# Attention and FFN over four batches: weighing ahead of q's projection, output product ahead of the next values

## The chip, the core and the metric

The kernel runs on one core of a Trainium2 chip. The metric is device time in microseconds of one execution. TensorE (PE in the profile) does the matrix products, VectorE (DVE) and ScalarE (ACT) the elementwise work, GpSimd (POOL) some elementwise work and the accumulating DMAs, and SyncE (SP) issues the other DMAs.

## What is computed

Input is x (4 batches, 256 tokens, 256 channels), a side tensor k of the same shape, a conditioning vector and weights. In short:

```
def layer(x, k, cond):
    a = bi_wkv(r=x, k=k, v=k, w1, u1, cond)      # two decaying scans over the tokens, one each way
    q, kk, v = split(a @ w_qkv.T + b_qkv)        # 16 heads of 16 channels
    p = softmax(causal(q @ kk.T / 4))
    x = x + (p @ v) @ w_out.T + b_out
    c = bi_wkv(r=x, k=k, v=k, w2, u2, cond)
    h = silu(c @ tern(W_up).T) * (c @ tern(W_gate).T)
    return x + h @ tern(W_down).T

def bi_wkv(r, k, v, w, u, cond):
    # a_t = a_(t-1)*decay + exp(k_t)*v_t ; b_t = b_(t-1)*decay + exp(k_t) ; forward and backward
    num = a_fwd + a_bwd - exp(k)*v + exp(u + k)*v
    den = b_fwd + b_bwd - exp(k)   + exp(u + k)
    return sigmoid(r) * num / max(den, 1e-8) * (0.8 + 0.2*tf)
```

`tern` rounds a weight to -1, 0 or 1 times its mean magnitude. Only `sigmoid(r)` of the second bi_wkv depends on the attention; its scans do not.

## The kernel before

Channels lie on the 128 partitions in two tiles (CT), tokens on the free axis, so one batch's tensor is 128x512. The order of each engine's work is written out by hand as one program per engine, with counting semaphores between them. Each program has a loop over b, a turn. A turn interleaves the attention of batch b with the FFN of batch f = b - 1, and at its end begins batch b + 1. "Border 1" is the end of turn 1 and the start of turn 2; "border 2" is that of turns 2 and 3; "border 0", between turns 0 and 1, is in its own branch of the code.

What stands at a border, by function and line:

- PE: `weigh(b, j)` (L1128) multiplies the probabilities of step j (0 to 5) with the values and with ones, so `attn_ps[:, 0]` gets the heads and `attn_ps[:, 1]` the row sums. `queries_or_keys(b, side)` (L992) projects q (side 0, into `acc_ps`) or k (side 1, into `turn_ps`). `values(b)` (L1002) projects v into `wide[1]`. `project(f)` (L1218) is the output product. `scores` (L1076, L1081) makes the scores for the row maxima, `up_gate` (L1027) the FFN's two products from `x2_hi` and then `x2_lo`, the float16 halves of the FFN's input.
- ScalarE: `high_halves` (L404) writes the upper float16 halves of q or k, `row_reciprocals` (L429, L431) gives 1/row sum by Ln and Exp, `extra_exp` (L371) an exponential of the second bi_wkv, `copy_values` (L415) moves v out of PSUM, `tanh_x1` (L454) starts the sigmoid of the new x, `silu_up` (L462) is the FFN's silu.
- VectorE: `low_halves` (L688), `refine` (L655, L660: one Newton step of a reciprocal), `normalize` (L707: heads times 1/row sum), `second_wkv` (L679), `backward` (L628, scans), `residual` (L713), `ffn_input` (L722, L725, L728: x_hi, x, x_lo), `maxima` (L703), `gate` (L771).
- SP: behind each half it issues DMAs from `halves` into `stacks` (L236 twice for the high halves, L240 once for the low ones). Six such transfers a batch, and `scores(b, 0)` waits for all of them (`stack_in`).

The waits that tie these together: `row_reciprocals` waits for the last weighing (`av_done`), `normalize` for the reciprocals, `project` for `normalize`, `residual` for `project`; `scores(b, 1)`, which overwrites `wide[1]`, waits for `copy_values`; `up_gate` waits for x_hi and x_lo.

Of the kernel before, what the change touches and what calls it, by code (L numbers as in the profile page):

```python
# [14 lines left out]
B, T, C = 4, 256, 256  # L15
# [29 lines left out]
def build(nc, x_d, k_d, cond_d, vec_d, wqkv_d, wo_d, wup_d, wgate_d, wdown_d, out_d):  # L45
    with ExitStack() as ctx:
# [305 lines left out]
        def _(act):  # L352
# [74 lines left out]
            def row_reciprocals(b):  # L427
                act.wait_ge(av_done, b + 1)
                nc.scalar.activation(row_rec[:, :], attn_ps[:, 1, :], ACT.Ln).then_inc(rowlog_done, 1)  # L429
                act.wait_ge(rowlog_done, b + 1)  # L430
                nc.scalar.activation(row_rec[:, :], row_rec[:, :], ACT.Exp, scale=-1.0).then_inc(rowrec_done, 1)  # L431
# [83 lines left out]
            for b in range(B):  # L515
                more, f = b + 1 < B, b - 1
                if b:
                    if b > 1:
                        row_reciprocals(f)
                        extra_exp(1, b)  # L520
                        copy_values(b)
                    nc.scalar.preload_act_table(ACT.Silu)
                    tanh_x1(f)
                    if b == 1:
                        copy_values(b)
                    if more:
                        sigmoid_x_by_tanh(b + 1)
                    for e in range(ET):
                        silu_up(f, e)
                        if e % EG == 0 and e:  # L530
                            high_hidden(f, e // EG - 1)
                        if b == 1 and e in (1, 3):

                            ternary_weights(2, slice(1024 * (e // 2), 1024 * (e // 2 + 1)))
                        if e == 5:
                            minus_maxima(b)
                    log_and_exp()
                    exp_probs(b, 0)
                    exp_probs(b, 1)
                    if more:  # L540
                        first_reciprocal(0, b + 1)
                    exp_probs(b, 2)
                    exp_probs(b, 3)
                    if b + 2 < B:
                        extra_exp(0, b + 2)
                    if not more:
                        tail_row_reciprocals(0)
                    exp_probs(b, 4)
                    if more:
                        high_halves(b + 1, 1)  # L550
                    else:
                        first_reciprocal(1, b)
                    exp_probs(b, 5)
                    if more:
                        first_reciprocal(1, b)
                        high_halves(b + 1, 0)
                else:
                    for i in range(3):
                        scale_weights(i)
                    ternary_weights(0)  # L560
                    minus_maxima(0)
                    ternary_weights(1)
                    key_exp(2)
                    exp_probs(0, 0)
                    exp_probs(0, 1)
                    first_reciprocal(0, 1)
                    exp_probs(0, 2)
                    extra_exp(0, 2)
                    exp_probs(0, 3)
                    key_exp(3)  # L570
                    exp_probs(0, 4)
                    extra_exp(1, 1)
                    exp_probs(0, 5)
                    first_reciprocal(1, 0)
                    row_reciprocals(0)
                    high_halves(1, 1)
                    high_halves(1, 0)
# [4 lines left out]
            f = B - 1  # L582
# [10 lines left out]
        def _(dve):  # L593
# [278 lines left out]
            for b in range(B):  # L872
                more, f = b + 1 < B, b - 1
                if b:
                    if b > 1:
                        normalize(f)
                        second_wkv(f)
                        if more:
                            backward(0, b + 1, 0)
                        else:  # L880
                            backward(1, b, 0)
                    residual(f)
                    ffn_input(f)
                    maxima(b, 0)
                    gate(f, 0)
                    maxima(b, 1)
                    gate(f, 1)
                    maxima(b, 2)
                    gate(f, 2)
                    maxima(b, 3)  # L890
                    gate(f, 3)
                    maxima(b, 4)
                    gate(f, 4)
                    maxima(b, 5)
                    gate(f, 5)
                    forward(1, b, 1)
                    gate(f, 6)
                    forward(1, b, 0)
                    gate(f, 7)
                    last_halves(f)  # L900
                    if not more:
                        add_extra(1, b)
                        sums(1, b)
                        bound_denominator(1, b)
                        tail_normalize(0)
                        finish(f)
                        continue
                    bound_denominator(0, b + 1)
                    backward(1, b, 1)
                    backward(1, b, 0)  # L910
                    refine(0, b + 1)
                    gate_first(b + 1)
                    first_wkv(b + 1)
                    finish(f)
                    if b + 2 < B:
                        forward(0, b + 2, 1)
                        forward(0, b + 2, 0)
                    bound_denominator(1, b)
                    low_halves(b + 1, 1)
                    if b + 2 < B:  # L920
                        backward(0, b + 2, 1)
                    else:
                        backward(1, b + 1, 1)
                    low_halves(b + 1, 0)
                    refine(1, b)
                else:
                    dve.wait_ge(abs_total, 1)
                    nc.vector.tensor_scalar(w_scale[:, :], acc_ps[:, 0, 0:3], 1.0 / (C * E), QUANT_EPS,
                                            ALU.mult, ALU.add).then_inc(scale_done, 1)
                    dve.wait_ge(scale_done, 1)  # L930
                    nc.vector.reciprocal(w_inv[:, :], w_scale[:, :]).then_inc(inv_done, 1)
                    nc.vector.tensor_scalar(up_scale[:, :], w_scale[:, 0:1], 1.0 / X_SCALE, None,
                                            ALU.mult).then_inc(scale_done, 1)
                    nc.vector.tensor_tensor(gd_scale[:, :], w_scale[:, 1:2], w_scale[:, 2:3],
                                            ALU.mult).then_inc(scale_done, 1)
                    dve.wait_ge(scale_done, 3)
                    nc.vector.tensor_scalar(out_scale[:, :], gd_scale[:, :], 1.0 / X_SCALE, None,
                                            ALU.mult).then_inc(scale_done, 1)
                    for j in range(NT):
                        maxima(0, j)  # L940
                    first_gate(1)
                    dve.wait_ge(bo_total, 1)
                    nc.vector.tensor_tensor(bo_v[:, :], acc_ps[:, 1, 0:2], vec[:, V_BO:V_BO + 2],
                                            ALU.add).then_inc(bo_done, 1)
                    bound_denominator(1, 0)
                    dve.wait_ge(scale_done, 4)
                    dve.wait_ge(bo_done, 1)
                    for half in (1, 0):
                        forward(0, 2, half)
                    for half in (1, 0):  # L950
                        backward(0, 2, half)
                    first_product(1, 0)
                    normalize(0)
                    second_product(1, 0)
                    low_halves(1, 1)
                    second_wkv(0)
                    low_halves(1, 0)

            f = B - 1
# [18 lines left out]
        def _(pe):  # L978
# [259 lines left out]
            for b in range(B):  # L1238
                more, f = b + 1 < B, b - 1
                if b:  # L1240
                    if b > 1:
                        values(b)
                    project(f)
                    if b == 1:
                        values(b)
                    if b == 1:

                        up_gate(f, 0, 0)
# [69 lines left out]
                queries_or_keys(b + 1, 1)  # L1318
                score_t(b, 5)
                weigh(b, 3)  # L1320
                queries_or_keys(b + 1, 0)
                weigh(b, 4)
                weigh(b, 5)

            tail_up_gate(0, (0,))
            tail_up_gate(1, (0,))
# [5 lines left out]
            f = B - 1  # L1332
# [51 lines left out]
```

## Time and profile before

| | |
|---|---|
| time, median of 3 runs | 177.93 us (177.90 to 178.07) |
| the profiled execution | 177.95 us |
| its span, first to last instruction | 176.2 us |
| TensorE busy | 147.7 us (84%), 1550 matmuls, 1550 weight loads |
| VectorE busy | 148.5 us (84%) |
| ScalarE busy | 115.1 us (65%) |
| GpSimd busy | 54.4 us (31%) |
| granted TensorE clock, mean | 0.984 |

A busy share says how much work an engine has, not what sets the end: with two engines at 84% it is the hand-overs between them. Border 1 lies between about 85 and 99 us of the span, border 2 between about 120 and 134 us, and there the chain of waits passes through PE, ScalarE, VectorE, PE and back again.

### The profile page before, as it was taken

What the parts mean: (1) busy time and instruction counts of PE and PEld (TensorE: products, weight loads), DVE (VectorE), ACT (ScalarE), POOL (GpSimd) and SP (SyncE); (2) the same over time, 40 slices, a digit from 0 to 9 for tenths busy, and PEclk for the clock granted to TensorE, in tenths of its full rate; (3) what the DMA queues carried; (4) which work ended last, traced back from release to release, by engine and by line L of the source; (5) the groups of instructions that cost most, each with busy time, mean ns of one, the idle gap of its engine ahead of it and who ended that gap; (6) DMA issues with size and microseconds to landing.
All of it is one profiled execution on the core that took longest, in us unless ns stands there. A gap on an engine that the chain in (4) does not pass through costs nothing.

```text
span 176.2 us, 3834 instructions
## 1 busy us (share of the span) xinstructions
PE 147.7 (84%) x1550; PEld 97.2 (55%) x1550; DVE 148.5 (84%) x256; ACT 115.1 (65%) x182; POOL 54.4 (31%) x57
## 2 busy tenths in 40 slices
PE   0008797978998899999999899999998999997991
PEld 0008672243376556754675467546754675686870
DVE  0799998999999979999878999994689999475672
ACT  2648896987996557498667354976562548965640
POOL 8700062999910076531000655310002331000000
PEclk9999999978999999999999999999999999999997
DMA  3899322606001323543830055447210000010001
GB/s 110 345 431 420 154 91 89 122 3 119 4 2 60 123 60 60 113 79 61 200 135 18 7 118 111 81 82 180 96 55 0 4 4 0 4 63 0 4 2 60
DMA packets 7146, 16.15 MB, mean 92 GB/s; under 512 B 920, under 2 KB 4184, under 8 KB 6744
## 3 DMA queue, kind: packets, MB, share of 16 engines
q1 hardware_dynamic: 5400, 10.52, 15.6%
q0 software_dynamic: 1440, 5.24, 15.1%
q8 instruction: 12, 0.20, 0.5%
q10 hardware_dynamic: 288, 0.14, 0.4%
q14 instruction: 6, 0.05, 0.1%
HBM read 6.43 MB, written 1.05 MB: 42 GB/s over the span
## 4 chain that ended last, share of the span: by engine, by line
PE 37%; DVE 22%; issue 6%; ACT 4%; POOL 2%; POOLq 1%; DVEq 0%; ACTq 0%
PE attn_ps L1128 7%; DVE row_max L703 7%; PE acc_ps L1055 4%; PE attn_ps L1027 4%; PE wide L1206 3%; PE wide L1101 2%; DVE hid L771 2%; PE attn_ps L1218 2%; PE wide L1106 2%; PE acc_ps L992 2%; PE turn_ps L992 2%; POOL hid_lo L292 2%; PE attn_ps L1170 2%; DVE bwd L628 1%; PE turn_ps L1183 1%
## 5 line engine op out<-in xcount | busy, mean ns | idle before, releaser
L703 DVE TENSOR_REDUCE row_max<-wide 128x4 f32<-128x1024 f32 (+1 forms) x24 | 28.8, 1218 | 1.1 <-PE wide L1081 1.1
L263 POOL TENSOR_TENSOR extra<-extra,k_t 128x512 f32<-128x512 f32 x7 | 9.7, 1382 | 62.6 <-DVE x_lo L728 43.8
L424 ACT ACTIVATE probs<-wide 128x1024 f32<-128x1024 f32 x24 | 23.9, 1021 | 4.3 <-PE wide L1106 3.3
L462 ACT ACTIVATE silu<-attn_ps,up_scale 128x256 f32<-128x256 f32 x24 | 11.3, 476 | 21.0 <-PE attn_ps L1027 20.9
L616 DVE TENSOR_TENSOR_SCAN fwd<-decay,ek 128x256 f32<-128x256 f32 x32 | 23.1, 770 | 0.0
L628 DVE TENSOR_TENSOR_SCAN bwd<-ek,decay 128x255 f32<-128x255 f32 x32 | 20.0, 677 | 0.0
L1226 PE MATMUL wide<-ones 128*128 128x128 f32 x24 | 4.5, 369 | 13.7 <-DVE fwd L822 13.7
L292 POOL TENSOR_TENSOR hid_lo<-hid,hid_hi 128x512 f16<-128x512 f32 x9 | 11.1, 1238 | 15.4 <-ACT hid_hi L469 15.4
L1027 PE MATMUL attn_ps<-x_lo,w_tern 128*128 128x256 f16 x96 | 13.9, 273 | 1.2 <-DVE x_lo L728 1.2
L1027 PE MATMUL attn_ps<-x_hi,w_tern 128*128 128x256 f16 x96 | 14.3, 274 | 0.6 <-DVE x_hi L722 0.6
L1128 PE MATMUL attn_ps<-probs,v_pad 128*32 128x256 f32 (+1 forms) x192 | 12.6, 334 | 0.7 <-ACT probs L424 0.6
L1128 PE MATMUL attn_ps<-probs,ones_pad 128*32 128x256 f32 (+1 forms) x192 | 12.2, 326 | 0.0
L1076 PE MATMUL wide<-mask_qk,identity_b 128*128 128x256 bf16 (+1 forms) x48 | 11.0, 311 | 1.4 <-DMA stack<-halves 0.8
L1226 PEld LDWEIGHTS wide<-ones 128*128 128x128 f32 x24 | 4.3, 282 | 13.7 <-issue 13.7
L771 DVE TENSOR_TENSOR hid<-silu,attn_ps 128x256 f32<-128x256 f32 x24 | 9.8, 410 | 1.9 <-ACT silu L462 1.7
L285 POOL TENSOR_SCALAR uk_top<-k_t,vec 128x512 f32<-128x512 f32 (+1 forms) x4 | 11.1, 2769 | 0.4
L1027 PEld LDWEIGHTS attn_ps<-x_lo,w_tern 128*128 128x128 f16 x96 | 9.1, 98 | 2.9 <-DVE x_lo L728 1.8
L1027 PEld LDWEIGHTS attn_ps<-x_hi,w_tern 128*128 128x128 f16 x96 | 8.2, 98 | 4.5 <-issue 2.2
L1055 PE MATMUL acc_ps<-hid_lo,w_tern 128*128 128x256 f16 x64 | 9.7, 273 | 1.2 <-POOL hid_lo L292 1.2
L1055 PE MATMUL acc_ps<-hid_hi,w_tern 128*128 128x256 f16 x64 | 9.8, 274 | 0.5 <-DVE hid_hi L787 0.5
L1081 PE MATMUL wide<-stack 63*128 63x128 f16 (+1 forms) x128 | 9.4, 246 | 0.0
L1101 PE MATMUL wide<-mask_kq,identity_b 128*128 128x256 bf16 (+1 forms) x36 | 8.5, 319 | 0.0
(150 smaller groups left out, 336.7 us busy)
## 6 DMA issues: line engine op xcount, KB each, us to landing
stack<-halves SPq DMA_DIRECT2D x24, 128.0 KB, 2.1
fwd<-extra POOLq DMA_DIRECT2D x5, 512.0 KB, 5.2
fwd<-bwd POOLq DMA_DIRECT2D x5, 512.0 KB, 4.5
w_raw<-wup_d SPq DMA_DIRECT2D x1, 1024.0 KB, 11.3
w_raw<-wgate_d SPq DMA_DIRECT2D x1, 1024.0 KB, 13.0
w_raw<-wdown_d SPq DMA_DIRECT2D x1, 1024.0 KB, 15.0
out_d<-x_t SPq DMA_DIRECT2D x4, 256.0 KB, 2.9
wqkv<-wqkv_d SPq DMA_DIRECT2D x1, 768.0 KB, 7.0
```

Source lines behind the costliest of these rows:

```text
L285: nc.gpsimd.tensor_scalar(uk_top[c][:, :, ct * T:(ct + 1) * T], k_t[:, 2 - c:B, ct, :], vec[:, u:u + 1], CLAMP, ALU.add, ALU.min).then_inc ...
L292: nc.gpsimd.tensor_tensor(hid_lo[:, g % 2], hid[:, g % 2], hid_hi[:, g % 2], ALU.subtract).then_inc(hidlo_done, 1)
L424: nc.scalar.activation(probs[:, j, :], flat(wide[j % 2][:, :, :]), ACT.Exp, scale=SOFTMAX_SCALE).then_inc(prob_done, 1)
L462: nc.scalar.activation(silu[:, e % 2], up, ACT.Silu, scale=up_scale[:, 0:1]).then_inc(silu_done, 1)
L616: nc.vector.tensor_tensor_scan(fwd[c][:, half, ct * T:(ct + 1) * T], d, ek[b % 3][:, half, ct * T:(ct + 1) * T], 0.0, ALU.mult, ALU.add).t ...
L628: nc.vector.tensor_tensor_scan(bwd[c][:, half, at], ek[b % 3][:, half, after], d, 0.0, ALU.add, ALU.mult).then_inc(bwd_done[c], 1)
L703: nc.vector.tensor_reduce(out, src, AX.X, ALU.max).then_inc(max_done, 1)
L771: nc.vector.tensor_tensor(hid[:, g % 2, e % EG], silu[:, e % 2], gated, ALU.mult).then_inc(hid_done, 1)
L1027: mm = nc.tensor.matmul(attn_ps[:, e % 2, w * T:(w + 1) * T], w_tern[w][:, at:at + P], half[:, dt, :], start=(w == 0 and dt == 0 and x == ...
L1055: mm = nc.tensor.matmul(acc_ps[:, dt, :], w_tern[2][:, at:at + P], half[:, g % 2, e, :], start=first, stop=(g == NG - 1 and e == EG - 1 an ...
L1101: nc.tensor.matmul(tile[:, a, :, 0:P], identity_b[:, :], mask_kq[:, :].unsqueeze(1).broadcast_to([P, per, P]), start=True, stop=False, ski ...
L1128: mm = nc.tensor.matmul(attn_ps[lo:lo + 32, what, ct * T + q0:(ct + 1) * T], left, prob[:, i % 2, i // 2, :], start=(j == 0), stop=(second ...
```

## The change

All edits are in the written order of the three engines' programs, at borders 1 and 2. On PE, `weigh(b, 4)` and `weigh(b, 5)` stand ahead of q's projection, and `project(f)` ahead of `values(b)`. On ScalarE, the row reciprocals stand ahead of q's high halves, and the copy of the values behind the tanh. On VectorE, `refine`, `normalize` and `second_wkv` stand ahead of q's low halves, and the backward scan of the other half, which was at the head of the next turn, right behind them.

```
 (ScalarE)
                 if b:
                     if b > 1:
-                        row_reciprocals(f)
                         extra_exp(1, b)
-                        copy_values(b)
                     nc.scalar.preload_act_table(ACT.Silu)
                     tanh_x1(f)
-                    if b == 1:
-                        copy_values(b)
+                    copy_values(b)
...
                     if more:
                         first_reciprocal(1, b)
+                        row_reciprocals(b)
                         high_halves(b + 1, 0)
 (VectorE)
                 if b:
-                    if b > 1:
-                        normalize(f)
-                        second_wkv(f)
-                        if more:
-                            backward(0, b + 1, 0)
-                        else:
-                            backward(1, b, 0)
                     residual(f)
...
                         backward(1, b + 1, 1)
+                    refine(1, b)
+                    normalize(b)
+                    second_wkv(b)
                     low_halves(b + 1, 0)
-                    refine(1, b)
+                    if b + 2 < B:
+                        backward(0, b + 2, 0)
+                    else:
+                        backward(1, b + 1, 0)
 (TensorE)
                 if b:
-                    if b > 1:
-                        values(b)
                     project(f)
-                    if b == 1:
-                        values(b)
+                    values(b)
...
                 weigh(b, 3)
-                queries_or_keys(b + 1, 0)
                 weigh(b, 4)
                 weigh(b, 5)
+                queries_or_keys(b + 1, 0)
```

TensorE at border 1, before, from the end of weighing 3. `attn_ps<-probs` is weighing, `acc_ps<-wkv,wqkv` q's projection, `wide<-wqkv,wkv` the values, `attn_ps<-heads_t,wo` the output product:

```order
L1128 MATMUL attn_ps<-probs,ones_pad 32x256 x4
L992 MATMUL acc_ps<-wkv,wqkv 128x256 [waits y_done]
L992 MATMUL acc_ps<-wkv,wqkv 128x256 x3
L1128 MATMUL attn_ps<-probs,v_pad 32x128 [waits prob_done]
L1128 MATMUL attn_ps<-probs,v_pad 32x128 x3
...
L1002 MATMUL wide<-wqkv,wkv 128x256 [waits prob_done]
L1002 MATMUL wide<-wqkv,wkv 128x256 x3
L1218 MATMUL attn_ps<-heads_t,wo 128x256 [waits heads_t_done]
L1218 MATMUL attn_ps<-heads_t,wo 128x256 x3
L1076 MATMUL wide<-mask_qk,identity_b 128x512 [waits stack_in]
```

The same place after the change:

```order
L1125 MATMUL attn_ps<-probs,ones_pad 32x256 x4
L1125 MATMUL attn_ps<-probs,v_pad 32x128 [waits prob_done]
L1125 MATMUL attn_ps<-probs,v_pad 32x128 x3
...
L989 MATMUL acc_ps<-wkv,wqkv 128x256 [waits y_done]
L989 MATMUL acc_ps<-wkv,wqkv 128x256 x3
L1215 MATMUL attn_ps<-heads_t,wo 128x256 [waits heads_t_done]
L1215 MATMUL attn_ps<-heads_t,wo 128x256 x3
L999 MATMUL wide<-wqkv,wkv 128x256 [waits prob_done]
L999 MATMUL wide<-wqkv,wkv 128x256 x3
L1073 MATMUL wide<-mask_qk,identity_b 128x512 [waits stack_in]
```

q's projection moved behind the weighing, and the output product took the place of the values.

VectorE at the same border, before. `err<-` are the two products of refine, `heads_t<-` is normalize, `wkv<-` second_wkv, `bwd<-` the backward scans:

```order
L628 SCALAR_TENSOR_TENSOR bwd<-ek,decay 128x255
L688 SCALAR_TENSOR_TENSOR halves<-acc_ps,vec,halves 128x256 [waits stack_in,hi_done_q]
L688 SCALAR_TENSOR_TENSOR halves<-acc_ps,vec,halves 128x256
L655 TENSOR_TENSOR err<-fwd,rec 128x512 [waits rec_done1]
L660 SCALAR_TENSOR_TENSOR err<-err,rec 128x512 [waits err_done1]
L707 TENSOR_TENSOR heads_t<-attn_ps,row_rec 128x512 [waits rowrec_done]
L679 SCALAR_TENSOR_TENSOR wkv<-fwd,gain,err 128x512 [waits recn_done1]
L628 SCALAR_TENSOR_TENSOR bwd<-ek,decay 128x255 [waits ekv_done,sum_in0]
L628 SCALAR_TENSOR_TENSOR bwd<-ek,decay 128x255
L713 SCALAR_TENSOR_TENSOR x_t<-attn_ps,bo_v,x_t 128x256 [waits proj_done]
```

And after the change:

```order
L626 SCALAR_TENSOR_TENSOR bwd<-ek,decay 128x255
L653 TENSOR_TENSOR err<-fwd,rec 128x512 [waits rec_done1]
L658 SCALAR_TENSOR_TENSOR err<-err,rec 128x512 [waits err_done1]
L705 TENSOR_TENSOR heads_t<-attn_ps,row_rec 128x512 [waits rowrec_done]
L677 SCALAR_TENSOR_TENSOR wkv<-fwd,gain,err 128x512 [waits recn_done1]
L686 SCALAR_TENSOR_TENSOR halves<-acc_ps,vec,halves 128x256 [waits stack_in,hi_done_q]
L686 SCALAR_TENSOR_TENSOR halves<-acc_ps,vec,halves 128x256
L626 SCALAR_TENSOR_TENSOR bwd<-ek,decay 128x255 [waits ekv_done,sum_in0]
L626 SCALAR_TENSOR_TENSOR bwd<-ek,decay 128x255
L711 SCALAR_TENSOR_TENSOR x_t<-attn_ps,bo_v,x_t 128x256 [waits proj_done]
```

The low halves of q moved from ahead of refine to behind second_wkv; the scans stay between them and the residual.

ScalarE at the same border, the difference. `row_rec` are the row reciprocals, `halves<-acc_ps` q's high halves, `v_pad` the copy of the values, `x<-x_t` the tanh:

```order
+L429 ACTIVATE row_rec<-attn_ps 128x512 [waits av_done]
+L431 ACTIVATE row_rec<-row_rec 128x512 [waits rowlog_done]
 L404 ACTIVATE halves<-acc_ps,vec 128x256 [waits stack_in,proj_done_q]
 L404 ACTIVATE halves<-acc_ps,vec 128x256
-L429 ACTIVATE row_rec<-attn_ps 128x512 [waits av_done]
-L431 ACTIVATE row_rec<-row_rec 128x512 [waits rowlog_done]
 L371 ACTIVATE extra<-uk_top 128x512 [waits uk_top_done1,extra_in1]
+L520 ACT_TABLE_LOAD
+L454 ACTIVATE x<-x_t 128x256 [waits x1_done] x2
 L415 ACTIVATE v_pad<-wide 128x16x16 [waits v_proj_done]
 L415 ACTIVATE v_pad<-wide 128x16x16
```

The reciprocals went ahead of q's halves, and the table load and the tanh ahead of the copies. SP's and GpSimd's programs keep their order.

## Rows read from the trace of the kernel before

**Rows 1.** Timeline of TensorE, border 1: start, us, instruction, count, idle before it.
```profile
86.90 1.99 PE L992 MATMUL acc_ps<-wkv,wqkv 128*128 128x256 f32 x8
88.83 0.43 PE L1128 MATMUL attn_ps<-probs,v_pad 128*32 128x128 f32 x8
...
90.71 1.99 PE L1002 MATMUL wide<-wqkv,wkv 128*128 128x256 f32 x8
92.89 1.99 PE L1218 MATMUL attn_ps<-heads_t,wo 128*128 128x256 f32 x8 [0.18 <-DVE heads_t L707]
94.72 0.59 PE L1076 MATMUL wide<-mask_qk,identity_b 128*128 128x512 bf16 x2
...
96.45 1.17 PE L1027 MATMUL attn_ps<-x_hi,w_tern 128*128 128x256 f16 x8
98.24 1.05 PE L1027 MATMUL attn_ps<-x_lo,w_tern 128*128 128x256 f16 x8 [0.62 <-DVE x_lo L728]
```

**Rows 2.** Timeline of ScalarE, border 1.
```profile
86.01 1.02 ACT L424 ACTIVATE probs<-wide 128x1024 f32<-128x1024 f32 x1
...
88.93 0.84 ACT L404 ACTIVATE halves<-acc_ps,vec 128x256 f16<-128x256 f32 x2 [0.56 <-PE acc_ps L992]
90.85 0.60 ACT L429 ACTIVATE row_rec<-attn_ps 128x512 f32<-128x512 f32 x1 [1.07 <-PE attn_ps L1128]
91.48 0.63 ACT L431 ACTIVATE row_rec<-row_rec 128x512 f32<-128x512 f32 x1
...
92.74 0.66 ACT L415 ACTIVATE v_pad<-wide 128x256 f32<-128x256 f32 x2
...
95.44 0.81 ACT L454 ACTIVATE x<-x_t 128x256 f32<-128x256 f32 x2 [0.73 <-DVE x_t L713]
```

**Rows 3.** Timeline of VectorE, border 1.
```profile
87.74 1.26 DVE L628 TENSOR_TENSOR_SCAN bwd<-ek,decay 128x255 f32<-128x255 f32 x2
89.81 0.88 DVE L688 SCALAR_TENSOR_TENSOR halves<-acc_ps,vec,halves 128x256 f16<-128x256 f32 x2 [0.81 <-ACT halves L404]
...
91.32 0.69 DVE L660 SCALAR_TENSOR_TENSOR err<-err,rec 128x512 f32<-128x512 f32 x1
92.14 0.69 DVE L707 TENSOR_TENSOR heads_t<-attn_ps,row_rec 128x512 f32<-128x512 f32 x1
...
94.92 0.88 DVE L713 SCALAR_TENSOR_TENSOR x_t<-attn_ps,bo_v,x_t 128x256 f32<-128x256 f32 x2 [0.25 <-PE attn_ps L1218]
...
97.49 0.69 DVE L728 TENSOR_TENSOR x_lo<-x,x_hi 128x512 f16<-128x512 f32 x1
```

**Rows 4.** SP's DMA issues: borders 0, 1 (k and q) and 2.
```profile
59.07 0.60 SPq L240 DMA_DIRECT2D stack<-halves  x1
...
86.76 1.78 SPq L236 DMA_DIRECT2D stack<-halves  x1
...
91.02 0.60 SPq L240 DMA_DIRECT2D stack<-halves  x1
...
125.62 1.34 SPq L236 DMA_DIRECT2D stack<-halves  x1
```

**Rows 5.** Timeline of TensorE, border 2.
```profile
133.48 1.05 PE L1027 MATMUL attn_ps<-x_lo,w_tern 128*128 128x256 f16 x8 [0.62 <-DVE x_lo L728]
```

**Rows 6.** Timeline of TensorE, border 0.
```profile
61.25 0.60 PE L1076 MATMUL wide<-mask_qk,identity_b 128*128 128x512 bf16 x2
...
62.99 1.05 PE L1027 MATMUL attn_ps<-x_lo,w_tern 128*128 128x256 f16 x8
63.87 0.38 PE L1076 MATMUL wide<-mask_qk,identity_b 128*128 128x256 bf16 x2
```

**Rows 7.** DMA queues, 86.9 to 87.0 and 125.4 to 125.5 us: packets, MB, share.
```profile
q8 instruction: 1, 0.02, 76.9%
...
q8 instruction: 1, 0.02, 69.6%
```

**Rows 8.** DMA queues of the page, whole span: packets, MB, share of 16 engines.
```profile
q8 instruction: 12, 0.20, 0.5%
```

## The prediction

> **What bounds the kernel now.** I read the page first. The kernel is a chain of turns, one a batch, in which TensorE, VectorE and ScalarE hand work to each other, so no busy share decides. I then read the chain of waits in order of time, which at both borders that the change touches goes: q's projection, weighing 4 and 5, reciprocals, normalizing, output product, residual, tanh, x_hi, x_lo, up and gate from x_lo, and then VectorE's gates and maxima one behind the other. The timelines of the three engines between 85 and 101 us show it piece by piece, and the reader should see four things.
>
> First, PE does q's projection at 86.90, weighing 4 and 5 from 88.83, and the next batch's values at 90.71 [rows 1]. Only the weighing is on the path to the reciprocals, which start at 90.85 [rows 2]; the 1.93 us of q's projection (86.90 to 88.83) stand ahead of it. Second, values at 90.71 fill the time in which the reciprocals and the normalizing run: the output product follows with only 0.18 us idle at 92.89, 0.06 us after normalizing ended at 92.83 [rows 1, 3]. Third, PE then works without a gap on scores and on x_hi until it waits 0.62 us for x_lo, at 98.24. Fourth, q's halves go to the stacks by DMA, and scores wait for these: q's third transfer is issued at 91.02 [rows 4], far ahead of the scores at 94.72, so that wait costs nothing today. Turn 2's border repeats turn 1's 35.24 us later (98.24 to 133.48) [rows 1, 5].
>
> **The change, part by part.** No instruction is added or removed.
>
> *TensorE, weighing ahead of q.* Weighing 4 and 5 take 90.71 - 88.83 = 1.88 us and the reciprocals start 1.93 us earlier, if the probabilities are there. They are: the last exponential ends at 87.03 [rows 2], and weighing 5 starts half of 1.88 behind 86.90, at 87.84. So the first reciprocal starts at 90.85 - 1.93 = 88.92. ScalarE is free: q's halves had waited 0.56 us for PE there before 88.93, so it had been free since 88.37. The second ends at 91.48 + 0.63 - 1.93 = 90.18.
>
> *VectorE.* Its backward scans end at 89.00 and the two products of refine are now in front of normalize. The second product lasts 0.69 us [rows 3]; with two of about 0.7 they end at about 90.35, a little after the reciprocals, and normalize runs from about 90.27 to 90.95, since an instruction may start just before the row ahead of it ends. The output product can start at 91.00 instead of 92.89. second_wkv, already in the sequence, ends near 91.60.
>
> *q's projection.* It moves from 86.90 to 86.90 + 1.88 = 88.78 and ends on PE at 90.71, ahead of 91.00. Its halves started on ScalarE 2.03 us after it (88.93 - 86.90), so now at 90.81, ending at 91.65. extra_exp and the table load follow, 0.6 and 1.3 us, and still precede tanh. VectorE takes q's low halves at 91.69, for 0.87 us, to 92.56. The second backward pair (1.26 us) goes to about 93.74. All three of SP's transfers of q move with the high halves: the third was issued at 91.02, 1.25 us behind 89.77, so it now goes at 92.90; its low halves are done by then.
>
> *The output product ahead of values.* It starts at 91.00. Product and values take 1.83 us of PE each (92.89 to 94.72). The product feeds the residual 2.03 us after its start (94.92 - 92.89), at 93.03, but VectorE is in its scans until 93.66. x_lo ends 3.26 us behind the residual's start (98.18 - 94.92), at 96.92 instead of 98.18. values lie beside that, and PE could start scores at 91.00 + 3.66 = 94.66. Copying the values now stands behind tanh: tanh starts 0.52 us behind the residual, at 94.18, and lasts 0.81; the copies, 0.66, are done near 95.6, and the second scores, who need them, come at 95.9. That is cover of 0.3 us; without it, it costs its excess one for one.
>
> *What is late next.* Scores must wait for the stacks. At border 0, which isn't changed, the third transfer went out at 59.07 [rows 4] and the scores started at 61.25 [rows 6], right behind its landing: 2.18 us. So scores start at 92.90 + 2.18 = 95.08, after a PE wait of 0.42 us. From scores to x_lo's block PE needs 96.45 - 94.72 = 1.73 and then eight x_hi matmuls: 0.88 where nothing stopped them (62.99 to 63.87) [rows 6], the 1.17 in [rows 1] hold a wait for x_hi. The x_lo block therefore starts at 95.08 + 2.61 = 97.69, and x_lo has been ready since 96.92. Against 98.24: 0.55 us gained. From there the sequence silu, gate, maxima is the same and shifts as a whole; VectorE has nothing else that waited longer.
>
> *Border 2.* The same, 35.24 us on, but q's second transfer took 1.34 us to issue there, against 0.60 typically [rows 4]. That is the one unknown. The only other slow issue in the trace is at 86.76, 1.78 us, in k's transfers. In both, a block of instructions is fetched by DMA at that very moment: 86.9 to 87.0 and 125.4 to 125.5 [rows 7]. The second falls while PE is in weighing 5. Since 128 instructions of weighing now come ahead of the 16 of q's projection (each matmul has its weight load, and float32 doubles them in the rows), the instruction at which a fetch is due comes up earlier, by roughly 1.93 less the 0.2 us for 16 more weighing instructions: about 123.7. k's issues are over by then and q's, at 126.9, not yet begun. I take the normal 0.60, for that reason: scores at 130.32, x_lo's block at 132.93, against 133.48: 0.55 gained. The bounds: if the issue stays slow, border 2 gives 0.55 - 0.74 = -0.19; if the stacks hold nobody up, PE's own readiness gives 94.66 + 2.61 = 97.27, a gain of 0.97 per border, and x_lo allows it.
>
> The Trainium skill bears on this (Runtime: NRT & Kernel Launch, Instruction fetch mechanics): every engine's instructions stream in by its own DMA, in blocks of 256. The page of this profile has 12 fetches on one queue [rows 8], and PE's 1,550 matmuls with as many weight loads would be 12 such blocks, so the trace agrees that these are PE's. By that page the crossing is "mostly hidden"; if so the slow issues have another cause and may stay, and the sum would be 177.6; if the fetch does it, it is 176.9.
>
> **Sum.** The profiled execution took 177.95 us (span 176.2), the median of the runs is 177.93, so the two may be used as one. 177.95 - 0.55 - 0.55 = 176.85 us, 0.6% less. The first border (batch 0 to 1) has its old order, and so has the tail.
>
> **The rivals.**
> - *The slow issue stays at border 2.* For it: only two cases tie it to the fetch, and both may be chance. Against it: the issues on either side of the two take 0.60. Then 177.95 - 0.55 + 0.19 = 177.59.
> - *Slower: q's transfers are slow at both borders.* The place is SP's second issue of q, the price what the two slow rows show: 1.18 us at border 1 (1.78 - 0.60) and 0.74 at border 2. It decides once a landing is over 0.55 us late, for then PE reaches x_lo's block later than it does today. 177.95 + (1.18 - 0.55) + (0.74 - 0.55) = 178.77. Against it: q's transfers at border 1 were normal, and no fetch in the trace comes near their new place.
> - *The stacks land sooner or scores need not wait:* 177.95 - 2 x 0.97 = 176.0. It needs 0.42 us off the 2.18, which nothing in the trace promises.
> - *The gain is taken back inside the turn*, by a wait that does not move with the border (POOL's accumulating transfers, on whose sums VectorE waits): 177.95. Against it: POOL's first work of a turn is released by x_lo, which comes 1.26 us earlier, and its other work by scans that shift too.
> - That the order of work isn't as described is excluded by the instruction lists shown above.
>
> **How the numbers follow.** The forecast has 0.57, the slow issue at border 2 0.20, slow at both 0.07, taken back 0.10, stacks sooner 0.06. The forecast's own range is 176.5 to 177.3. The range of 176.3 to 177.75 holds the forecast and the slow issue at border 2 (177.59), and leaves out the slow case, the fast one and most of "taken back". A measurement of this kernel tells about 0.2% from nothing, that is 177.57 and 178.29. The forecast, the fast case and nearly half of the second lie below: 0.73. The rest of the second and most of "taken back" are the same: 0.17. Slower: 0.10.
>
> **What the changed profile would show.** The first reciprocal at 88.9 and normalize at 90.3; output product at 91.0; residual at 93.7 behind the scans; scores at 95.1 with PE idle 0.4 us for the stacks' DMA; no idle for x_lo and its block at 97.7; at border 2 the second issue of q at 0.6 us and the fetch near 123.7. I am wrong if scores wait more than 0.9 us, if the copies of values end them instead of the DMA, or if the distance from border 1's x_lo block to border 2's grows above 35.24.

## Result: 0.5% faster, near the forecast

The changed kernel takes 176.99 us, median of 9 runs (176.79 to 177.55), against 177.91 (177.88 to 178.07) before in the same rounds: ratio 0.9951, 95% interval 0.9942 to 0.9961. The forecast was 176.85 with a range of 176.3 to 177.75. The profiled execution took 176.97 us, so it can be set against 177.95 before: 0.98 us less. The nine runs of the changed kernel spread over 0.76 us, those of the kernel before over 0.19; what goes with that is shown below. Every ratio here is taken over the runs that lie within 1.5% of their kernel's fastest.

The head of the page after, beside 84%, 84% and 65% before:

```profile
span 175.2 us, 3834 instructions
PE 146.7 (84%) x1550; PEld 98.0 (56%) x1550; DVE 147.9 (84%) x256; ACT 114.6 (65%) x182; POOL 54.5 (31%) x57
```

No engine's busy time moved by more than 1.0 us (TensorE; VectorE 0.6, ScalarE 0.5), so the page alone would not tell where the time went. The timelines do. TensorE after, border 1 (answers to [rows 1]):

```profile
86.77 0.40 PE L1125 MATMUL attn_ps<-probs,v_pad 128*32 128x128 f32 x8
...
88.63 1.99 PE L989 MATMUL acc_ps<-wkv,wqkv 128*128 128x256 f32 x8
90.81 1.99 PE L1215 MATMUL attn_ps<-heads_t,wo 128*128 128x256 f32 x8 [0.18 <-DVE heads_t L705]
92.64 1.89 PE L999 MATMUL wide<-wqkv,wkv 128*128 128x256 f32 x8
95.32 0.61 PE L1073 MATMUL wide<-mask_qk,identity_b 128*128 128x512 bf16 x2 [0.80 <-DMA stack<-halves]
...
97.06 1.05 PE L1024 MATMUL attn_ps<-x_hi,w_tern 128*128 128x256 f16 x8
97.94 1.04 PE L1024 MATMUL attn_ps<-x_lo,w_tern 128*128 128x256 f16 x8
```

The 0.62 us for x_lo is gone, and 0.80 us for the stacks stands in its place, earlier (`stack<-halves` are SP's transfers of q's and k's halves). ScalarE and VectorE after (to [rows 2, 3]):

```profile
88.77 0.60 ACT L429 ACTIVATE row_rec<-attn_ps 128x512 f32<-128x512 f32 x1 [0.57 <-PE attn_ps L1125]
```
```profile
90.06 0.69 DVE L705 TENSOR_TENSOR heads_t<-attn_ps,row_rec 128x512 f32<-128x512 f32 x1 [0.37 <-ACT row_rec L431]
...
93.50 0.85 DVE L711 SCALAR_TENSOR_TENSOR x_t<-attn_ps,bo_v,x_t 128x256 f32<-128x256 f32 x2
...
96.04 0.69 DVE L726 TENSOR_TENSOR x_lo<-x,x_hi 128x512 f16<-128x512 f32 x1
...
99.09 0.42 DVE L769 TENSOR_TENSOR hid<-silu,attn_ps 128x256 f32<-128x256 f32 x1 [1.22 <-ACT silu L462]
```

x_lo is ready at 96.73, and its block on PE begins 1.2 us later: VectorE's first gate then waits 1.22 us. SP's issues (to [rows 4]), and TensorE at border 2 (to [rows 5]):

```profile
91.53 1.18 SPq L236 DMA_DIRECT2D stack<-halves  x2
92.75 0.74 SPq L240 DMA_DIRECT2D stack<-halves  x1
...
126.49 1.18 SPq L236 DMA_DIRECT2D stack<-halves  x2
127.71 0.60 SPq L240 DMA_DIRECT2D stack<-halves  x1
```
```profile
129.89 0.60 PE L1073 MATMUL wide<-mask_qk,identity_b 128*128 128x512 bf16 x2 [0.40 <-DMA stack<-halves]
...
132.51 1.04 PE L1024 MATMUL attn_ps<-x_lo,w_tern 128*128 128x256 f16 x8
```

From the start of q's third issue to the scores it is 2.57 us at border 1 and 2.18 at border 2. At border 2 q's second issue took 1.34 us before; now both of L236 take 1.18 together. The x_lo blocks came forward by 98.24 - 97.94 = 0.30 us and, at border 2, by 133.48 - 132.51 = 0.97 us in all, so 0.67 of its own. That 0.97 accounts for the 0.98 between the two profiled executions.

### The profile page after: what moved, and what is told of

Its sections match the earlier page's. It is cut to its first block, busy times and chain, and to the rows that moved or that the text cites. A ratio compares the mean times of both kernels' runs of the same rounds, so it can differ in the third digit from the quotient of the medians.

```text
span 175.2 us, 3834 instructions
## 1 busy us (share of the span) xinstructions
PE 146.7 (84%) x1550; PEld 98.0 (56%) x1550; DVE 147.9 (84%) x256; ACT 114.6 (65%) x182; POOL 54.5 (31%) x57
## 3 DMA queue, kind: packets, MB, share of 16 engines
q0 software_dynamic: 1440, 5.24, 15.2%
## 4 chain that ended last, share of the span: by engine, by line
PE 34%; DVE 18%; issue 6%; DMA 4%; ACT 3%; SPq 3%; POOL 2%; POOLq 1%; DVEq 0%; ACTq 0%
DVE row_max L701 7%; PE attn_ps L1125 5%; PE attn_ps L1024 5%; PE acc_ps L1052 4%; DMA stack<-halves 4%; PE wide L1203 3%; SPq L236 3%; DVE hid L769 3%; PE wide L1073 2%; PE turn_ps L989 2%; PE wide L1098 2%; PE wide L1103 2%; POOL hid_lo L292 2%; PE attn_ps L1167 2%; PE wide L1078 2%
```

## Experiments

All in rounds with the kernel before, whose medians were 177.93 to 177.95 us in them. "Landing" is the time from a transfer's issue to its arrival, as the profile gives it.

**The changed kernel again.**

> The changed kernel once more, for its spread. Its profile has scores waiting for the stacks' DMA at both borders: q's third transfer landed 2.57 us after its issue at border 1 (a block of instructions was fetched just then) and 2.18 at border 2. Theory: the 0.75 us between its fastest and slowest run come from how late these transfers land, which is now on the path. It then expects 176.8 to 177.5 us, and in this profile a distance from q's third issue to the scores of 2.2 to 2.9 at border 1 that goes with the run's own time. Rival: the spread is noise of the chip; then the kernel before, in the same rounds, spreads as much (it spread 0.19).

177.10 us (176.81 to 177.15; ratio 0.9948, 0.9936 to 0.9960). Beside it the kernel before went from 177.91 to 178.24, ten of its eleven runs within 0.09 us. By full spread (0.34 against 0.33) these rounds alone don't exclude noise; over all rounds the changed kernel's 14 runs fill 176.79 to 177.55, while 43 of the other's 49 lie between 177.88 and 178.09. The profiled run took 176.81. The scores at border 1, here and in the next kernel's profiled run (177.17 us):

```profile
95.18 0.61 PE L1073 MATMUL wide<-mask_qk,identity_b 128*128 128x512 bf16 x2 [0.28 <-DMA stack<-halves]
```
```profile
95.53 0.61 PE L1075 MATMUL wide<-mask_qk,identity_b 128*128 128x512 bf16 x2 [1.43 <-DMA stack<-halves]
```

q's third transfer went out at 92.74, 92.75 and 92.77 in the three profiles, the scores started 2.44, 2.57 and 2.76 us later, and the times are 176.81, 176.97 and 177.17 us: the time follows the start of the scores (95.18, 95.32, 95.53) one for one. The first theory holds for what three profiles can show; that the slowest runs (177.55) land later still was not seen. What stands at border 1 and not at border 2: on a second queue for instructions, q14, a block was fetched at that moment, 92.7 to 92.8 us,

```profile
q14 instruction: 1, 0.01, 39.1%
```

at border 2 none was. In the kernel before, this block came at 93.3, when q's third transfer (issued at 91.02, landing 2.1 us) had arrived. The table load on ScalarE isn't the difference: it starts 0.71 us ahead of q's third issue at both borders (92.04 and 127.00). More on this under the last pair of kernels.

**Values first again.**

```
-                    project(f)
-                    values(b)
+                    if b > 1:
+                        values(b)
+                    project(f)
+                    if b == 1:
+                        values(b)
```
(and the copy of the values ahead of the table load)

> The change without its second part: weighing stays ahead of q's projection, but the values stand ahead of the output product again, with their copy ahead of the table load. Theory (scores wait for the stacks, so which of the two products comes first is hidden): the product starts near 92.4, the residual near 94.4, x_lo ends near 97.7, just at the time (97.7 to 97.9) at which PE comes to its block; 177.0 us, within 0.3 of the changed kernel. Rival (the output product's place is what gains, since all of residual, tanh and x_lo hang on it): 1.83 us later per border, a time back at 177.9 or above.

176.88 us (176.80 to 177.17), ratio 0.9940 (0.9927 to 0.9953): the same as the whole change. The output product comes at 92.21 instead of 90.81, x_lo is ready at 97.39, and PE, held 1.43 us by the stacks, reaches its block at 98.15:

```profile
92.21 1.89 PE L1217 MATMUL attn_ps<-heads_t,wo 128*128 128x256 f32 x8
...
98.15 1.04 PE L1026 MATMUL attn_ps<-x_lo,w_tern 128*128 128x256 f16 x8
```

So what the change gains comes from the weighing ahead of q's projection, with the orders of ScalarE and VectorE that go with it; the output product's new place is hidden behind the wait for the DMA. The second profile of the changed kernel says the same: there the output product started at 91.18 instead of 90.81 (VectorE had waited 0.98 us for an accumulating DMA), and that run was the faster one.

**Only the output product first.**

```
 (the kernel before, with)
                     project(f)
                     values(b)
```
(and the copy of the values behind the tanh; q's projection ahead of weighing 4 and 5 as before)

> The kernel before with only the second part: q's projection stays ahead of weighing 4 and 5, and the output product goes ahead of the values, their copy behind the tanh. Theory: normalize still ends at 92.8, so PE stands idle some 2.2 us that the values filled; product at 92.9, values at 94.7, scores at 96.55, x_lo's block at 99.2 instead of 98.24: 0.9 us more per border, 179.8 us. Rival (a product early is worth something by itself): 177.9 or less.

182.18 us, median of six from 179.69 to 183.05; ratio 1.0159 (1.0125 to 1.0193) over the three shortest, 179.69, 181.35 and 181.36. Slower by what was worked out (179.8) and then more. The profiled run took 181.35. Border 1 goes as expected (product 92.89 after 2.10 us idle, x_lo's block at 99.11). At border 2 PE idles the same 2.10 us and then runs slowly:

```profile
92.89 1.99 PE L1216 MATMUL attn_ps<-heads_t,wo 128*128 128x256 f32 x8 [2.10 <-DVE heads_t L705]
...
129.00 3.14 PE L1216 MATMUL attn_ps<-heads_t,wo 128*128 128x256 f32 x8 [2.10 <-DVE heads_t L705]
131.93 2.47 PE L1000 MATMUL wide<-wqkv,wkv 128*128 128x256 f32 x8
```

The busy time by stretch of this run (columns: PE, PEld, DVE, ACT, POOL, granted clock, DMA share, GB/s) has the clock at 0.50 there, the lower of its two levels:

```profile
128.00:130.00 2.00, 1.00 (x4) 0.88 (x5) 1.87 (x4) 1.98 (x3) 0.00 (x0) 0.92 0.38 132
130.00:132.00 2.00, 2.00 (x7) 1.53 (x6) 0.78 (x2) 0.04 (x1) 0.00 (x0) 0.50 0.00 0
132.00:134.00 2.00, 2.00 (x8) 1.69 (x7) 1.64 (x4) 0.81 (x2) 0.00 (x0) 0.72 0.00 0
```

From the start of the output product to the scores it is 5.24 us there (129.00 to 134.24) instead of 3.56 (92.89 to 96.45), 1.68 us more, and the profiled run took 1.66 us more than the fastest (179.69), which was not profiled. So the values between weighing and output product were not only useful work moved early: they kept PE from a gap after which, the second time, the clock fell.

**Two queues for q's transfers.**

```
                         high_halves(b + 1, 0)
+                        act.wait_ge(zeros_q, 2)
+                        act.wait_ge(hi_done[0], b + 2)
+                        act.dma_start(stacks[(b + 1) % 2][2::4, 0, :, :], halves[:, 0, 0, :, :]).then_inc(stack_in, 16)
```
(and SP leaves that transfer out)

> The changed kernel, with q's second high transfer at borders 1 and 2 issued by ScalarE, right behind q's high halves, instead of by SP, so that SP's last one need not queue behind it: it can go when the low halves are done, near 92.45 instead of 92.75. Theory (the landing of q's last transfer ends scores' wait): scores 0.3 us earlier per border, limited by PE at 94.5, so about 0.6 us less than the changed kernel, 176.4. Rival (the transfers themselves or a fixed latency from the first one decide): no change, 177.0. Third: the issue costs ScalarE about 0.6 us ahead of the table load and delays tanh; then slower than the changed kernel.

176.54 us (176.50 to 176.97), ratio 0.9925 (0.9913 to 0.9937): 0.45 to 0.56 us less than the changed kernel's two medians, as the first theory said. The profiled run is its slowest (176.97), so no trace shows the typical one. At border 1 it too had its late landing (issue at 92.47, scores at 95.62, which is 0.30 later than in the changed kernel), but at border 2 scores no longer wait at all:

```profile
127.70 0.53 SPq L240 DMA_DIRECT2D stack<-halves  x1
```
```profile
127.89 1.89 PE L1002 MATMUL wide<-wqkv,wkv 128*128 128x256 f32 x8
129.81 0.60 PE L1076 MATMUL wide<-mask_qk,identity_b 128*128 128x512 bf16 x2
```

The third rival is there as well, but small: tanh starts 0.27 us later (94.27 against 94.00), right behind the table load.

**x_lo ahead of the second scores.**

```
                     scores(b, 0)
+                    if b > 1:
+                        up_gate(f, 0, 0)
+                        up_gate(f, 0, 1)
                     scores(b, 1)
```
(with `up_gate(f, 1, ...)` behind the second scores)

> The changed kernel, and at borders 1 and 2 PE does the first up and gate block (x_hi and x_lo of e = 0) ahead of the second scores, and the second block behind them. Theory (in the changed kernel scores wait for the stacks while x_lo is ready 1.2 us before PE's block for it, so the first gate waits for PE): x_lo's block starts at 96.8 instead of 97.9 and the first gate near 97.9 instead of 99.1 at border 1, and 0.8 earlier at border 2; the second gate comes some 0.3 late; about 1.4 us less, 175.6. Rival (VectorE's maxima are the bound, each waiting for its scores, so pushing back scores 1 gives the gain back): 177.0 or more.

176.25 us (176.22 to 176.41), ratio 0.9906 (0.9893 to 0.9919): 0.74 to 0.85 us less than the changed kernel, half of what was expected. TensorE and VectorE:

```profile
96.84 0.60 PE L1024 MATMUL attn_ps<-x_lo,w_tern 128*128 128x256 f16 x4
...
99.66 0.61 PE L1024 MATMUL attn_ps<-x_hi,w_tern 128*128 128x256 f16 x4
...
101.18 0.61 PE L1024 MATMUL attn_ps<-x_hi,w_tern 128*128 128x256 f16 x4
```
```profile
97.99 0.42 DVE L769 TENSOR_TENSOR hid<-silu,attn_ps 128x256 f32<-128x256 f32 x1
...
99.73 0.42 DVE L769 TENSOR_TENSOR hid<-silu,attn_ps 128x256 f32<-128x256 f32 x1 [0.19 <-ACT silu L462]
...
101.25 0.42 DVE L769 TENSOR_TENSOR hid<-silu,attn_ps 128x256 f32<-128x256 f32 x1
```

The first gate is 1.10 us earlier (97.99 against 99.09), the second 0.83 (it had been expected 0.3 late). Then PE, no longer VectorE, sets the pace: a pair of scores and up_gate takes 1.52 us (99.66 to 101.18), where VectorE's pairs had followed at 1.46 us (100.56 to 102.02 in the changed kernel). And PE, now early, waits 0.38 us at 110.56 for the row maxima's DMA. At border 2 normalize is only 0.26 us ahead of the changed kernel (124.76 against 125.02). So three quarters of the 1.10 us were given back within the turn.

**Both.**

> The previous one with ScalarE issuing q's second high transfer. Theory (with the x_lo block moved up, the end of x_lo on VectorE binds and no longer the landing): no more than 0.2 us better than that kernel, or 0.2 worse through tanh, which the issue delayed by 0.24 us: about 175.6. Rival (the landing still binds): 0.3 to 0.6 us better.

176.66 us (176.66 to 176.98), ratio 0.9930 (0.9917 to 0.9944): 0.41 us worse than the last kernel, which has x_lo ahead but issues on one queue. x_hi waits for the tanh that the issue pushed back (94.79 against 94.54), x_lo's block starts at 97.06 instead of 96.84 (0.22 later), and at border 2 at 131.89 instead of 131.49 (0.40 later in all). x_lo binds now and the landing no longer, as expected; the cost was twice what I allowed.

**Both reorderings, values first.**

> As the first of this group, but with the values ahead of the output product again. Theory (the output product's earlier place gave nothing only because scores' wait hid it): once x_lo binds it must show. x_lo ends 0.66 us later at border 1 (97.39 against 96.73) and 0.5 to 0.7 at border 2, so 1.0 to 1.3 us slower than with the product first: 176.7. Rival (the product's place is worth nothing in itself): the same as with the product first.

177.52 us, median of twelve (177.50 to 179.14), ratio 0.9995 (0.9974 to 1.0017): by medians 1.27 us slower than with the product first, at the upper end of the expected 1.0 to 1.3. So once x_lo binds, the output product's place is worth something, and its size fits. Nine of the twelve runs lie between 177.50 and 177.83; three took 178.95 to 179.14, the profiled one among them. In that one PE had waited 1.35 us for the stacks and 0.52 for x_lo at border 1, and the granted clock fell right behind (same columns):

```profile
94.00:98.00 4.00, 2.13 (x18) 1.06 (x18) 3.64 (x7) 2.31 (x5) 0.54 (x1) 0.94 0.10 35
98.00:102.00 4.00, 4.00 (x29) 2.10 (x27) 2.26 (x4) 0.95 (x2) 2.90 (x3) 0.64 0.42 83
```

So its trace doesn't stand for the median. The absolute figure was forecast at 176.7 and missed by 0.8, which is what "x_lo ahead of the second scores" had already missed by.

**Border 0 too.**

> As the first of this group, and the same reordering at border 0. There scores 1 stand between x_lo, ready at 61.8, and its block at 63.0, while the first gate waits 0.62 us. Theory: block at 62.1, first gate near 63.5 instead of 64.1, behind the maxima of scores 0: 0.5 us more gained, 175.1. Rival (turn 1 has slack elsewhere, such as ternary weights on ScalarE or the wait for a sum): 175.6.

176.01 us (175.76 to 176.51), ratio 0.9893 (0.9880 to 0.9906): the lowest median of all, 1.1% less than the kernel before. The first gate of turn 1 came at 63.45 instead of 64.13 in the changed kernel, but by the last gate but two of that turn half was lost (71.55 against 71.90), TensorE showing no idle row in between. 0.24 us remained of the expected 0.5 by medians; the two intervals overlap, so that this part is likely rather than shown.

**Moving the instruction fetches.**

```
             pe.wait_ge(ident_made, 1)
+            for _ in range(15):
+                nc.tensor.matmul(wide[0][:, 0, 0:1], ones[:, :], ones[:, 0:1], start=True, stop=True)
             pe.wait_ge(den_done[0], 1)
```

> The changed kernel with 15 one-column matmuls added where PE stands idle before its first work (near 10 us), so the work that counts is not touched; they put every later instruction of PE 60 further on in its stream (each counts twice in float32, with its weight load). Theory (a transfer's issue is slow when a block of PE's instructions is fetched during it, and such a block is due every 256 instructions): from the fetches of the two kernels a fetch follows some 1.95 us behind PE's place, so a block comes near 92.0 us, in q's second issue at border 1. That issue takes 1.3 to 1.8 us instead of 0.6, q's third goes out 0.7 to 1.2 late, scores start that much later, and the time is 0.4 to 1.0 us more than the changed kernel's 177.0; k's second issue (1.8 at 86.7) goes back to 0.6. Rival (the slow issues have another cause): k's stays 1.8 and q's 0.6, time 177.0.

> The same with 32 such matmuls, 128 instructions. Theory: blocks come near 82 and near 89.7 us, between the transfers; k's second issue and q's are both 0.6, and the time is the changed kernel's, 176.8 to 177.1, since k's delay was hidden. Rival: k's second issue stays 1.8. Should the added matmuls themselves cost time, this run shows it for the other too.

Both came out slower than forecast: 180.18 (178.79 to 180.77; ratio 1.0112, 1.0065 to 1.0158) and 178.15 us (177.49 to 180.38; ratio 1.0014, 0.9986 to 1.0041). The profiled executions took 178.79 and 177.84, 1.82 and 0.87 us more than the changed kernel's 176.97. The second's blocks came at 82.7 and 90.1, as aimed; the first missed its aim, its blocks came at 87.2 and 98.1 and not at 92. But both also moved a block somewhere else, to 27.0 us, in the middle of the first batch's transfers, where the changed kernel has none between 22.3 and 31.7:

```profile
q8 instruction: 1, 0.02, 100.4%
```

In the 15-matmul kernel SP issued the last of these transfers at 26.47 and in 0.60 us, to the hundredth as in the changed kernel. Its landing, and the first scores that wait for it, in the changed kernel and then with 15 and with 32 matmuls:

```profile
DMA to landing us min/median/max: 2.1/2.1/2.1
28.65 0.60 PE L1073 MATMUL wide<-mask_qk,identity_b 128*128 128x512 bf16 x2 [0.81 <-DMA stack<-halves]
```
```profile
DMA to landing us min/median/max: 3.8/3.8/3.8
30.27 0.60 PE L1073 MATMUL wide<-mask_qk,identity_b 128*128 128x512 bf16 x2 [2.42 <-DMA stack<-halves]
```
```profile
29.68 0.61 PE L1073 MATMUL wide<-mask_qk,identity_b 128*128 128x512 bf16 x2 [1.69 <-DMA stack<-halves]
```

The granted clock was 1.00 up to there. The scores are 1.62 and 1.03 us late, and at border 1 the distance from q's third issue to the scores is 2.77 and 2.41 us instead of 2.57. That makes 1.62 + 0.20 = 1.82 and 1.03 - 0.16 = 0.87: the whole of both differences. The 15 matmuls themselves cost nothing, since they end at 7.98 us and PE's first own work starts at 13.63; the 32 end at 15.23 and push q's third issue from 26.47 to 26.62.

The traces of all twelve kernels say the same. They hold 282 transfers of q and k, at the start and at the three borders, whose landing can be read. Where a block, on q8 or on q14 (the two instruction queues of the profile), came between 0.1 us ahead of the start of the issue and 1.5 us behind it (64 cases), the landing was 2.4 to 3.9 us. Where none fell from 0.7 us ahead of the issue to 2.2 us behind it (192 cases), the landing was 2.1 or 2.2 for every transfer that SP issued (2.4 for ScalarE's at border 2). The 26 between these bounds are mixed, 2.1 to 2.9. At border 1 in all eight traces with weighing first and q's transfers on SP alone, the q14 block fell on q's third transfer, and the scores started 2.41 to 2.88 us behind its issue; at border 2 none did, and it was 2.17 or 2.18.

So a block that is fetched while a transfer is under way makes it land late: two kernels moved a block there and the landing was late, and in the 15-matmul kernel the rows of SP and PE up to it are otherwise the same from the first batch's transfers on. A slow *issue* is something else. k's at border 1, in the changed kernel, then with 15 and with 32 matmuls:

```profile
86.74 1.81 SPq L236 DMA_DIRECT2D stack<-halves  x1
```
```profile
87.79 1.19 SPq L236 DMA_DIRECT2D stack<-halves  x2
```
```profile
87.19 1.19 SPq L236 DMA_DIRECT2D stack<-halves  x2
```

The slow issue went away with the block that had come at 86.9. But it was also away in the second profile of the changed kernel, where the block came at 87.2, still within that issue (86.74 to 87.34), and in "values first" a block at 87.7 fell into an issue that took its 0.60; the landings were late there all the same, 3.1 and 3.2 us. Every issue over 1.0 us (eight in all) had a block in it or up to 0.6 us ahead of it, as had the five of q's third at border 1 that took 0.74 to 0.91; not every block made an issue slow. Which of them does stays open.

## Why the prediction was right

Point by point:

- *Weighing ahead of q.* The reciprocals came at 88.77 (predicted 88.92), normalize at 90.06 (90.27), the output product at 90.81 (91.00). Nearly all of the 0.15 us more came from PE: weighing 4 started at 86.77, straight behind weighing 3, where q's projection had started at 86.90. I had left that switch at its old price. It moved q's projection, and with it all of q's transfers, by the same 0.15.
- *Residual behind the scans*, 93.50 (93.66), and x_lo at 96.73 (96.92): right, and hidden.
- *The new wait for the stacks*: right in kind, and it set the result. The two-queue kernel shows it from one side and values-first from the other. None of the three signs of being wrong appeared: scores waited 0.80 and 0.40 us (limit 0.9), the copies of the values were done at 95.35, ahead of the second scores at 96.19, and the x_lo blocks are 34.57 us apart.
- *Its size*: at border 2 exactly the 2.18 us of border 0, so 0.55 + 0.15 = 0.70 us gained (measured 0.67). At border 1 it was 2.57, so 0.70 - 0.39 = 0.31 (measured 0.30). This is the one term that was mis-sized: I read the landing off one clean case, border 0, and wrote that no fetch in the trace comes near the new place of q's transfers, having looked at queue q8 alone. The kernel before had a block on q14 at 93.3, and the third transfer moved to 92.75, where that block, now at 92.7, met it. The rival "slow at both borders" had priced a slow issue, not a late landing.
- *The slow issue at border 2*: gone, as forecast. The block came at 123.8 (forecast 123.7). The same reckoning hit in the 32-matmul kernel and missed by 5 us in the 15-matmul one, so it isn't a rule to rely on. By the Trainium skill (Runtime: NRT & Kernel Launch, Instruction fetch mechanics) such a crossing is mostly hidden. The traces agree for the engine that fetches: q's projection runs through the block at 123.8 in its usual 1.99 us. They don't for a DMA under way: k's third transfer, issued at 122.35, landed 3.8 us later, which nothing waited for.
- *The change's second part*: I priced its cover right but did not draw the conclusion that it was worth nothing. By the values-first kernel the x_lo block would have been no later for it (x_lo was ready at 97.39, ahead of the forecast block at 97.69). The sentence to write would have been: scores at 95.08 by the stacks, whichever product comes first.
- *Sum*: 0.31 + 0.70 = 1.01 us expected with these two corrections, 0.98 measured, 1.10 forecast (0.92 between the medians). Two slips nearly cancel, 0.30 us of gain and 0.39 us of late landing that I had both left out; that the total came so close is luck to that extent.

## What to carry to other kernels

When work moves ahead of a projection whose result leaves by DMA, count from that projection through halves, issues in series and landing to the first reader: the landing is what is late next, and since it varies, the kernel's time then varies with it. Look for instruction blocks on every queue of the profile, at the new place of the transfer as well as the old one. Ask of every part of a change whether the wait that binds afterwards hides it. And when one engine's hand-over is taken away, work out the next engine's pace per step (here 1.46 against 1.52 us), for that decides how much of the gain is still there at the end of the turn.

## What the runs showed of the hardware

- A transfer of 128 KB from `halves` to `stacks` lands 2.1 or 2.2 us after its issue on SP; with a block of instructions fetched while it was under way it landed 2.4 to 3.9 us after its issue (64 cases in twelve traces; two kernels that had moved a block there had their first scores 1.62 and 1.03 us later).
- An issue on SP that takes 0.60 us took 1.01 to 1.81 in eight cases, each with such a block in it or up to 0.6 us ahead of it; other issues with a block in them took 0.60.
- The same idle gap of 2.10 us on PE ahead of 92.9 us left the granted clock at 1.00, and ahead of 129.0 us in the same execution it was followed by a fall to 0.50, the lower level; the output product then took 3.14 us instead of 1.99. A gap's price can't be read from one place.
- A one-column float32 matmul is two in the rows, each with its weight load, and took 0.44 us (15 of them, 30 in the rows, in 6.56 us; 32 in 13.81).
